# A recommendation model (DLRM) on one core: one 256-column Gram matmul for each group of items, and streamed weights kept split in device memory

### What does this kernel compute?

```python
def _dlrm_forward(numerical_input, categorical_inputs, emb_tables, bot_params, top_params):
    x = numerical_input                                   # 2048 x 13
    for w, b in bot_params:                               # 512, 256, 128
        x = jax.nn.relu(x @ w.T + b)
    bottom = x
    emb = jax.vmap(lambda tbl, idx: tbl[idx])(emb_tables, categorical_inputs.T)   # 26 tables, 128 wide
    concat = jnp.concatenate([bottom[:, None, :], jnp.transpose(emb, (1, 0, 2))], axis=1)
    inter = jnp.einsum('bnd,bmd->bnm', concat, concat)    # the Gram matrix of 27 items per sample
    ti, tj = jnp.tril_indices(NUM_TABLES + 1, -1)
    inter_flat = inter[:, ti, tj]
    pad = jnp.zeros((numerical_input.shape[0], 1), dtype=bottom.dtype)
    y = jnp.concatenate([bottom, inter_flat, pad], axis=1)
    for w, b in top_params[:-1]:                          # 1024, 1024, 512, 256
        y = jax.nn.relu(y @ w.T + b)
    w, b = top_params[-1]
    return y @ w.T + b
```

### What was edited?

A Gram step now has four groups (eight steps to a unit). Each group is one matmul whose moving operand is the high and the low part side by side (2 x 128 columns); the two products land side by side in PSUM. ScalarE copies the first product's diagonal blocks to X (four copies a step), and VectorE adds the second one to X in place (four additions a step). The streamed weights are split in segment 0 only; each split piece (high and low part, 1 MB) is stored to an internal tensor in device memory, and in segments 1 to 7 it is loaded from there straight into a ring that has four slots instead of two. Two of the slots lie in the half of A that only the bottom network used.

```diff
-GROUPS = 8
+GROUPS = 4
+SLOTS = 4
...
-    return steps + [("split", 0, 0), ("split", 0, 1)]
+    return steps + [("split", 0, k) for k in range(SLOTS)]
...
-    return with_splits(steps, seg, n)
+    return with_splits(steps) if seg == 0 else steps
...
+def slot_used(seg, k):
+
+    if seg == 0 and k < SLOTS:
+        return NB
+    return BLK_AT["block", seg, L1 + k - SLOTS] if k >= SLOTS else BLK_AT["block", seg - 1, L3 + k - SLOTS]
...
-        gp = ctx.enter_context(nc.psum_tensor("gp", [P, 2, GROUPS, GRAM_N], F32))
+        gp = ctx.enter_context(nc.psum_tensor("gp", [P, 2, GROUPS, 2, GRAM_N], F32))
...
+        rest = A[:, 16:32].rearrange("p (i a) n -> p i (a n)", i=4)
+        ring = [Wring[:, 0], Wring[:, 1], rest[:, 0:2], rest[:, 2:4]]
...
-            with sp.Fori(0, SEGS - 1) as seg:
+            for k in range(STREAM):
+                sp.wait_ge(w_lo, raw_number(k))
+                if k + 2 < STREAM:
+                    sp.dma_start(raw[:, k % 2, :], wstream[k + 2]).then_inc(raw_landed[k % 2], 16)
+                sp.dma_start(w_split[k], slot(k)).then_inc(w_saved[k % SLOTS], 16)
+            for i in range(SLOTS):
+                sp.wait_ge(w_saved[i], 16 * (STREAM // SLOTS))
+            for seg in range(1, SEGS):
                 for k in range(STREAM):
-                    reload(seg, k)
-            for k in range(STREAM - 2):
-                reload(SEGS - 1, k)
+                    sp.wait_ge(block_done, slot_used(seg, k))
+                    sp.dma_start(slot(k), w_split[k]).then_inc(w_landed[k % SLOTS], 16)
...
                 elif kind == "gram":
                     U, h = a
                     act.wait_ge(gp_done, GRAMS * U + h + 1)
-                    for s in range(S // 2):
+                    for s in range(S):
                         dst, src = gram_views(s, U, h)
-                        last = act.activation(dst, src, ACT.Copy)
-                    last.then_inc(gp_act, 1)
+                        act.activation(dst, src[:, :, 0], ACT.Copy).then_inc(gp_act, 1)
...
                 elif kind == "gram":
                     U, h = a
-                    dve.wait_ge(gp_done, GRAMS * U + h + 1)
-                    for s in range(S // 2, S):
+                    for s in range(S):
+                        dve.wait_ge(gp_act, S * (GRAMS * U + h) + s + 1)
                         dst, src = gram_views(s, U, h)
-                        last = dve.tensor_copy(dst, src)
+                        last = dve.tensor_tensor(dst, src[:, :, 1], dst, ALU.add)
                     last.then_inc(gp_dve, 1)
...
                         if kind == "part":
                             pe.wait_ge(block_emptied, BLK_AT[blk] - 2)
-                            pe.wait_ge(w_lo, raw_number(seg, q))
+                            if seg == 0:
+                                pe.wait_ge(w_lo, raw_number(q))
+                            else:
+                                pe.wait_ge(w_landed[q % SLOTS], 16 * ((seg - 1) * (STREAM // SLOTS) + q // SLOTS + 1))
...
                     if GRAMS * U + h >= 2:
-                        pe.wait_ge(gp_act, GRAMS * U + h - 1)
                         pe.wait_ge(gp_dve, GRAMS * U + h - 1)
                     for i in range(GROUPS):
                         p = S * (GROUPS * h + i)
-                        out = gp[0:GRAM_M, h % 2, i, 0:S * GRAM_W].rearrange("p (s m) -> p s m", s=S)
                         half = E[:, 0, p:p + S, :].rearrange("d s m -> d (s m)")[:, 0:GRAM_M]
-                        pe.matmul(out, half, E[:, 0, p:p + S, 0:GRAM_W], start=True, stop=False)
-                        last = pe.matmul(out, half, E[:, 1, p:p + S, 0:GRAM_W], start=False, stop=True)
+                        both = E[:, :, p:p + S, :].rearrange("d h s m -> d h (s m)")
+                        last = pe.matmul(gp[0:GRAM_M, h % 2, i], half, both, start=True, stop=True)
                     last.then_inc(gp_done, 1)
```

More of the change, by code:

```diff
@@ L58 @@
 GRAM_N = S * ITEM_PITCH
-GRAM_W = ITEMS + 1
 CHUNK = 4
@@ L187, in segment_schedule @@
     if n == SEGS:
-        return with_splits(halves(b), seg, None)
+        return halves(b)
     steps = weave(b[:18], front_steps(n), LEAD)
@@ L193, in segment_schedule, with with_splits @@
     steps += ahead_steps(n + 1) + b[22:] + back_steps(n, 2, 3)
-    return with_splits(steps, seg, n)
+    return with_splits(steps) if seg == 0 else steps
 AHEAD = 1
 LEAD = 0
-def with_splits(steps, seg, nxt):
+def with_splits(steps):
     out, due = [], []
@@ L210, in with_splits @@
         if st[0] == "block" and L1 <= st[2] < L3:
-            k = st[2] - L1 + 2
+            k = st[2] - L1 + SLOTS
             if k < STREAM:
-                due = [("split", seg, k)]
-    return out + ([("split", nxt, 0), ("split", nxt, 1)] if nxt else [])
+                due = [("split", 0, k)]
+    return out
 SCHEDULE = [head_schedule()] + [segment_schedule(s) for s in range(SEGS)]
@@ L244, with raw_number, dlrm @@
 TP_AT, TP_A, TP_D, BLK_AT, SPLIT_AT = number_steps()
-def raw_number(seg, k):
-    return RAW_HEAD + STREAM * seg + k + 1
-def dlrm(nc, idx, xt, bw0, bw1, bw2, bias, w4, b4, wt0, wt3, wstream, tables, y):
+def raw_number(k):
+    return RAW_HEAD + k + 1
+def slot_used(seg, k):
+    if seg == 0 and k < SLOTS:
+        return NB
+    return BLK_AT["block", seg, L1 + k - SLOTS] if k >= SLOTS else BLK_AT["block", seg - 1, L3 + k - SLOTS]
+def dlrm(nc, idx, xt, bw0, bw1, bw2, bias, w4, b4, wt0, wt3, wstream, tables, w_split, y):
     with ExitStack() as ctx:
@@ L265, in dlrm @@
         w4raw = sb("w4raw", [P, 2], F32)
-        A = sb("A", [P, 16, TILE], F32R)
+        A = sb("A", [P, 32, TILE // 2], F32R)
         B = sb("B", [P, 16, TILE // 2], F32R)
@@ L275, in dlrm @@
         E = sb("E", [P, 2, P, ITEM_PITCH], F32R)
-        X = sb("X", [P, P, ITEMS], F32)
+        X = sb("X", [P, SEG_UNITS[0] * P // S, ITEMS], F32)
         R = sb("R", [P, ITEMS, S, ITEMS], F32)
@@ L282, in dlrm @@
         tp = ctx.enter_context(nc.psum_tensor("tp", [P, 2, 512], F32))
-        gp = ctx.enter_context(nc.psum_tensor("gp", [P, 2, GROUPS, GRAM_N], F32))
+        gp = ctx.enter_context(nc.psum_tensor("gp", [P, 2, GROUPS, 2, GRAM_N], F32))
         mp = ctx.enter_context(nc.psum_tensor("mp", [P, 2, 512], F32))
+        Awide = A[:].rearrange("p (a c) n -> p a (c n)", c=2)
+        rest = A[:, 16:32].rearrange("p (i a) n -> p i (a n)", i=4)
+        ring = [Wring[:, 0], Wring[:, 1], rest[:, 0:2], rest[:, 2:4]]
         Bwide = B[:].rearrange("p (a c) n -> p a (c n)", c=2)
@@ L301, in dlrm @@
         w4_hi = sem("w4_hi")
+        w_saved = [sem(f"w_saved{i}") for i in range(SLOTS)]
+        w_landed = [sem(f"w_landed{i}") for i in range(SLOTS)]
         tp_done, tp_act, tp_dve = sem("tp_done"), sem("tp_act"), sem("tp_dve")
@@ L337, in _, with slot @@
             for k in range(2):
-                sp.wait_ge(w_lo, raw_number(0, k) - 2)
+                sp.wait_ge(w_lo, raw_number(k) - 2)
                 sp.dma_start(raw[:, k, :], wstream[k]).then_inc(raw_landed[k], 16)
-            def reload(seg, k):
-                sp.wait_ge(w_lo, seg * STREAM + raw_number(0, k))
-                sp.dma_start(raw[:, k % 2, :], wstream[(k + 2) % STREAM]).then_inc(raw_landed[k % 2], 16)
-            with sp.Fori(0, SEGS - 1) as seg:
+            def slot(k):
+                return ring[k % SLOTS].rearrange("p h c -> p (h c)").bitcast(F32)
+            for k in range(STREAM):
[6 more added lines that the diff above has]
+            for seg in range(1, SEGS):
                 for k in range(STREAM):
-                    reload(seg, k)
-            for k in range(STREAM - 2):
-                reload(SEGS - 1, k)
+                    sp.wait_ge(block_done, slot_used(seg, k))
+                    sp.dma_start(slot(k), w_split[k]).then_inc(w_landed[k % SLOTS], 16)
             sp.wait_ge(block_emptied, len(BLK_AT))
@@ L356, in _ @@
         def _(pool):
-            offs, lanes = (X[:].rearrange("p a b -> p (a b)").bitcast(I32)[:, c:c + UNITS * TABLES] for c in (0, 1536))
+            offs, lanes = (R[:].rearrange("p n s m -> p (n s m)").bitcast(I32)[:, c:c + UNITS * TABLES] for c in (0, 1536))
             offs = offs.rearrange("p (a t) -> p a t", t=TABLES)
@@ L405, in gram_views @@
             q = P // S * (U - FIRST_UNIT[unit_segment(U)]) + GROUPS * h
-            at_s = slice(s * GRAM_W, s * GRAM_W + ITEMS)
-            return X[32 * s:32 * s + rows, q:q + GROUPS, :], gp[32 * s:32 * s + rows, h % 2, :, at_s]
+            at_s = slice(s * ITEM_PITCH, s * ITEM_PITCH + ITEMS)
+            return X[32 * s:32 * s + rows, q:q + GROUPS], gp[32 * s:32 * s + rows, h % 2, :, :, at_s]
         def tp_bank(st):
@@ L429, in bottom_tiles @@
             if b < 4:
-                return A[:, 8 * (t % 2) + b], A[:, 8 * (t % 2) + 4 + b], b
+                return Awide[:, 8 * (t % 2) + b], Awide[:, 8 * (t % 2) + 4 + b], b
             return Bwide[:, 4 * (t % 2) + b - 4], Bwide[:, 4 * (t % 2) + b - 2], b
@@ L446, in raw_parts @@
```

(25 more changed lines are left out.)

### Where does the old version spend its time?

The page is one execution under the profiler, slowest core; times in us unless marked ns, Lnnn a source line. Parts: engine busy times, 40 slices in busy tenths (PEclk is TensorE's granted clock), DMA queues, the critical chain, the costliest instruction groups (busy, mean ns, idle before and its releaser), DMA issues.

```text
span 676.0 us, 13425 instructions
## 1 busy us (share of the span) xinstructions
PE 635.6 (94%) x5200; PEld 607.8 (90%) x5200; DVE 453.8 (67%) x1012; ACT 348.6 (52%) x664; POOL 439.2 (65%) x425
## 2 busy tenths in 40 slices
PE   2879779989999999999999999999999999999997
PEld 1558569979999999999999999999999999998987
DVE  5885366565857677676857686767767685757563
ACT  3554354455545555555646464555555564645342
POOL 6777777777777777777777767776777767200000
PEclk9989789999999999999999999999999999999999
DMA  4452313365425633464336533553346432532251
GB/s 135 121 159 55 83 48 112 112 176 146 111 85 169 180 102 113 118 200 141 109 82 199 147 106 81 171 176 102 112 116 202 142 102 83 171 100 67 86 161 32
DMA packets 28977, 82.97 MB, mean 123 GB/s; under 512 B 8659, under 2 KB 8915, under 8 KB 28915
## 3 DMA queue, kind: packets, MB, share of 16 engines
q1 hardware_dynamic: 15604, 54.84, 26.7%
q0 software_dynamic: 13312, 27.29, 14.8%
HBM read 82.08 MB, written 0.01 MB: 121 GB/s over the span
## 4 chain that ended last, share of the span: by engine, by line
PE 77%; POOL 9%; DVE 5%; issue 3%; DMA 2%; ACT 2%; ACTq 0%; POOLq 0%
PE mp L661 19%; PE mp L663 17%; PE mp L662 17%; POOL G L378 9%; PE gp L766 8%; PE gp L765 7%; PE tp L748 6%; PE tp L776 2%; DVE Z L607 2%; DMA G<-tables,idx_all 1%; DVE B L544 1%; DMA raw<-wstream 1%; ACT R L526 1%; ACT staged L463 1%; PE tp L787 1%
## 5 line engine op out<-in xcount | busy, mean ns | idle before, releaser
L378 POOL DMA_INDIRECT G<-tables,idx_all x416 | 436.7, 1050 | 139.8 <-issue 123.4
L463 ACT ACTIVATE staged<-mp,biases 128x256 f32<-128x256 f32 (+1 forms) x200 | 99.2, 499 | 190.0 <-PE mp L663 186.7
L661 PE MATMUL mp<-A,Wring 128*128 128x256 f32 (+1 forms) x544 | 164.5, 302 | 2.6 <-ACT staged L463 2.3
L663 PE MATMUL mp<-A,Wring 128*128 128x256 f32 (+1 forms) x544 | 157.3, 289 | 0.0
L662 PE MATMUL mp<-A,Wring 128*128 128x256 f32 (+1 forms) x544 | 157.1, 289 | 0.0
L544 DVE TENSOR_TENSOR Wring<-raw,Wring 128x1024 fp32r<-128x1024 f32 (+2 forms) x99 | 119.3, 1212 | 45.6 <-ACT Wring L481 39.1
L766 PE MATMUL gp<-E 128*123 128x112 f32 x512 | 113.9, 272 | 0.0
L765 PE MATMUL gp<-E 128*123 128x112 f32 x512 | 110.5, 265 | 0.8 <-DVE E L547 0.8
L661 PEld LDWEIGHTS mp<-A,Wring 128*128 128x128 f32 x544 | 103.6, 190 | 5.4 <-ACT staged L463 3.0
L662 PEld LDWEIGHTS mp<-A,Wring 128*128 128x128 f32 x544 | 103.8, 191 | 1.4
L663 PEld LDWEIGHTS mp<-A,Wring 128*128 128x128 f32 x544 | 103.2, 190 | 1.8
(11 more groups left out here) (60 smaller groups left out, 1008.2 us busy)
## 6 DMA issues: line engine op xcount, KB each, us to landing
raw<-wstream SPq DMA_DIRECT2D x96, 512.0 KB, 3.6
G<-tables,idx_all POOLq DMA_INDIRECT x416, 2.7
raw<-wt SPq DMA_DIRECT2D x5, 512.0 KB, 4.0
raw<-xt SPq DMA_DIRECT2D x2, 384.0 KB, 3.3
raw<-bw SPq DMA_DIRECT2D x1, 512.0 KB, 3.7
idx_all<-idx SPq DMA_DIRECT2D x1, 208.0 KB, 2.6
raw<-bw SPq DMA_DIRECT2D x1, 192.0 KB, 2.6
raw<-bw SPq DMA_DIRECT2D x1, 128.0 KB
```

The costliest lines, as they stand in the source:

```text
L378: pool.indirect_dma_start(G[:, t * D:(t + 1) * D], None, tables, bass.IndirectOffsetOnAxis(idx_all[:, U * TABLES + t:U * TABLES + t + 1], ...
L463: act.activation(staged[:, (ns - 1) % 2, 0:w], mp[:, mp_bank(st), 0:w], ACT.Relu, bias=biases[:, col:col + 1]).then_inc(block_emptied, 1)
L661: pe.matmul(o, whi, xhi, start=(k == 0), stop=False)
L663: last = pe.matmul(o, wlo, xhi, start=False, stop=(k == last_k))
```

### How fast was the old version?

| what | before |
|---|---|
| time, median of 3 | 678.38 us |
| the profiled execution: time, span | 677.76 us, 676.0 us |
| TensorE matmul busy | 635.6 us (94%) |
| VectorE busy | 453.8 us (67%) |
| ScalarE busy | 348.6 us (52%) |
| GpSimd busy | 439.2 us (65%) |
| TensorE busy between 120 and 613 us, in stretches of 40 us | 36.9, then 39.6 to 40.0 us |
| TensorE busy, 645 to 676 us | 25.72 of 31 us |
| VectorE copies X<-gp, 128 of them | 380 to 389 ns each |
| last Gram matmul starts at | 604.6 us |
| streamed-weight queue: bytes, share of 16 DMA engines' span | 54.84 MB, 26.7% |
| gather queue: bytes, share | 27.29 MB, 14.8% |

### What was predicted before the run?

GpSimd's gathers were taken to bound the kernel: everything behind them moves up by 20 us and the last segment gains some 4 us more, making a span of 652 us and a time of 654 us, range 638 to 672.

### Did it help?

Faster: a run takes 4.0% less time than it did.

| | before | changed |
|---|---|---|
| time, median of 4 | 678.63 us | 652.02 us |
| ratio, 95% interval | | 0.9602 [0.9548, 0.9655] |
| profiled execution: time, span | 677.76, 676.0 us | 649.92, 647.8 us |
| TensorE / VectorE / ScalarE busy | 635.6 / 453.8 / 348.6 us | 595.7 / 442.4 / 348.0 us |
| GpSimd busy | 439.2 us | 420.0 us |

The timeline of TensorE after, beside the earlier trace rows (start, duration, instruction). Four Gram matmuls take 0.48 us, so 0.12 us each, like any other 256-column matmul. Sixteen narrow ones took 1.66 us before for as many samples as eight wide ones, which now take 0.96 us.

A forecast was written before the change was run, and what follows sets the result against it.

The forecast's parts named there:

- GpSimd sets the pace, with 70 us for a segment: Steady segments: 52 gathers at 1.35 us each need 70 us on GpSimd, more than TensorE needs, so gathers set the pace.
- TensorE's own need: Steady segments: 128 narrow Gram matmuls become 64 wide ones, 13.3 us becomes about 7.5, so TensorE alone would need 67 us.
- One reading beside it: Kernel before, steady segments: TensorE was read as over 99% busy between 120 and 613 us.
- The missing term: Head and segment 0: no loss was priced; VectorE might set the pace in segment 0, where splits and additions meet.
- VectorE's additions: Gram steps: VectorE gains 512 short additions, estimated at 0.3 us each, 154 us together, without setting the pace.
- an earlier last gather: End of the gathers: they end at 566 instead of 579.8 us, and everything behind moves up by 20 us.
- 4 us from the last segment: Last segment: it gains some 4 us more, since no split chain holds its weights.
- ScalarE's busy time: Whole kernel: ScalarE trades about evenly and does not set the pace.
- The feared way to a slower kernel: Streamed loads double in bytes, slowing gathers from 1.35 to 1.45 us: about 696 us; chance of slower 0.08.

### Why the forecast time was right, and its main step wrong

The change merged pairs of narrow Gram matmuls into single 256-column ones, with VectorE adding the second product, and split the streamed weights once instead of eight times. The forecast was 654 us, the measured time is 652.02 us (before: 678.63 us). The direction and the size were right, but the reasoning had one wrong step and one missing term, whose errors cancel in part. That the time came out within 2 us is therefore in part luck.

**Main cause of the outcome.** TensorE set the pace before and sets it after (between 180 and 560 us it is busy in 378.05 of 380 us before and in 377.68 us after), and the change takes work from it. The distance from one segment to the next fell from 73.38 to 67.90 us; over six segments that is 32.9 us. Against it stand 7.65 us lost before the first segment boundary, and 3.0 us more are gained at the end: 28.2 us of span. For four groups of four samples, two Gram products were eight matmuls in 0.83 us and are now four in 0.48 us. Sixteen such sets are in a segment: 16 x 0.35 = 5.6 us, and 5.5 us were measured.

**Both parts are needed.** The Gram part alone (wide matmuls and additions, weights still split in every segment) gave 667.76 us (ratio 0.984), the weight part alone (weights split once, Gram step as before) 685.4 us (1.0095), both together 652.02 us (0.960). With the Gram part alone, VectorE had the additions and all splits (535.9 us busy against 442.4 us with both parts), TensorE waited for it, and a segment took 71.17 us. The weight part alone left a segment at 73.66 us, although VectorE had 98 us less to do and gathers were shorter; only the end behind the last segment boundary gained, 3.1 us. So in the steady segments the weight part pays only by making room on the other engines for the Gram part: 71.17 becomes 67.90 us. The waits name VectorE as the engine that lacked it; GpSimd, with 70.3 us of gathers in 71.17, was close behind, and the two were not tried apart.

**The wrong step: "GpSimd sets the pace, with 70 us for a segment".** The forecast took the mean gather of before, 1.05 us and 0.30 us of issue, as a fixed cost, and so held a segment at 70 us, above TensorE's 67 us. The gathers became shorter: 1003 ns in the mean, and 978 ns between 180 and 560 us, where GpSimd waited 12.7 us for TensorE. With 0.30 us of issue, 52 of them are 66.5 us, just under TensorE's 67.90. With half of the gathers left out a segment still took 67.87 us, and the time was 652.63 us. So they do not set the pace. Whether gathers of 1.05 us would have held the changed kernel at 70 us was not tried. The gather length follows the long VectorE subtractions that split weights: with those in every segment a gather took 1050 ns (before) and 1052 ns (Gram part alone); with those in one segment only, 1003 ns (changed) and 987 ns (weight part alone).

**TensorE's own need** was put at 67 us; 67.90 us was measured, so that term was sound. One reading beside it was too high: TensorE was busy in 98.9% of the time between 120 and 613 us before the change, and over 99% only from 160 us on.

**The missing term: head and segment 0.** The forecast gave no price to the start, and it lost 7.65 us there. Two causes show in the trace. First, in the head (everything ahead of the first top network) no other work covers the Gram steps, and eight short steps, each with four copies and then four additions, take longer than four steps of plain copies did: VectorE's additions of pairs, next in the chain, start at 94.64 instead of 91.31 us, and the first matmul of the top network at 101.92 instead of 98.89. TensorE's granted clock was 0.50 to 0.57 from 78 to 96 us, near the lower of its two levels (1.2 GHz), after it had been busy for 11.6 of the 18 us from 60 to 78; in the kernel before it was 0.72 to 1.0, after 14.0 busy us. Second, the four splits at the end of the head need two more loads of raw weights; ScalarE waited for them 5.2 and 3.1 us with block outputs queued behind, and TensorE stood still 7.82 us. With two of these splits moved into segment 0 the first boundary came 3.3 us earlier and the time was 648.71 us; most of the rest came back as waits for gathers, 7.5 instead of 2.4 us, two of which landed 7.3 and 7.8 us after their issue, where in the kernel before the longest took 4.5 us. The second cause is the greater one at this boundary: with the weight part alone the boundary came 9.2 us late, with the Gram part alone 0.8 us. With the Gram part alone the first matmul of the top network started 3.2 us late as well (102.11 us), so the Gram part wins back in segment 0 most of what it loses in the head.

**How the errors met.** The forecast counted 20 us from an earlier last gather and 4 us from the last segment, 24 us in all. Measured were 32.9 from the segments, less 7.65 at the start, 25.2 us, and 3.0 at the end. The sum was off by 4 us, while the segments gave 13 us more than the forecast had for them and the start took 8 us that it had left out. The 4 us for the last segment were sound: 3.0 us, and 3.1 us with the weight part alone.

**Off the path as forecast:** VectorE's additions were put at 154 us and took 136 us (266 ns each), ScalarE's busy time stayed (348.6 and 348.0 us). The feared way to a slower kernel, doubled weight traffic that lengthens every gather, did not appear in the steady segments (978 ns a gather against 1049 ns in the same stretch before). In segment 0, where the DMA engines also store and were fully busy at 378 and 417 GB/s in two stretches of 6 us, gathers took GpSimd 1072 ns between 105 and 176 us against 1033 ns before, but 1022 ns with the weight part alone, which has the same stores. What grew there is the time until a gather has landed, up to 7.7 us instead of 4.5 us at most.

### What carries over to other kernels?

When two engines are both near full, a mean duration of one of them is not a fixed cost: look at which of the other engine's instructions its long cases overlap with, and whether the change takes those away. Price the head and the first segment by themselves, where a chain of short steps on two engines has nothing to hide behind and where one-time stores meet loads. A part of a change that is slower alone may still be what lets the other part pay, so time both parts alone before one is dropped.

### What did the runs show of the hardware?

A gather on GpSimd is longer while VectorE runs a 128x1024 subtraction of two operands in SBUF. In the kernel before, between 180 and 560 us, the 106 gathers that overlap such a split took 1.158 us in the mean, the 167 others 0.978 us; with the Gram part alone it was 1.180 us (112) against 0.972 us (168). In the changed kernel, where no split runs in that stretch, the 125 gathers that overlap an addition X<-gp,X, which reads one operand in PSUM and one in SBUF, took 0.978 us and the 164 others 0.975 us. More traffic does not do it: with the weight part alone the DMA engines moved 218 instead of 134 GB/s in this stretch and a gather took 0.962 us. A pair of a split and a gather in the kernel before, from its timeline:

```profile
346.33 1.23 DVE L544 TENSOR_TENSOR Wring<-raw,Wring 128x1024 fp32r<-128x1024 f32 x1 [1.03 <-ACT Wring L481]
...
346.54 1.83 POOL L378 DMA_INDIRECT G<-tables,idx_all  x1 [0.30 <-issue]
```

The Trainium skill, "GPSIMD Engine Reference", section Specifications, says that GpSimd's SBUF interfaces are shared with VectorE and contended by VectorE instructions with two SBUF inputs; both sides of these numbers agree with it. That a shared interface is the mechanism was not shown by an experiment of its own.

The time from the issue of a gather to its landing is another matter. Between 180 and 560 us its median was 2.7 us before and 4.8 us with the weight part alone, while the gathers themselves were shorter. That the traffic is the cause is not shown: with half of the gathers left out of the changed kernel, at 206 GB/s, the median was 3.1 us.

A 112-column matmul with fresh 123-column weights starts 0.104 to 0.108 us after the one before it, a 256-column one 0.12 us: less than half of the columns saved hardly anything, and so two products side by side cost little more than one. The Trainium skill, "TensorE: Matmul & The Clock Gate", section "LDWEIGHTS (loading the stationary operand)", puts the time to load the stationary operand, in ns, at the number of its columns divided by 1.2; for 123 columns that is an estimate of 102.5 ns, close to the distance between the narrow matmuls here.
